# Gated stage of a decoder kernel: order of its gate preparation, issuer of the region fills, and number of payload buffers

### What is the reference?

```python
x = ln(x + L0_attn(x))                    # masked self attention, stage a0
x = ln(x + L0_xattn(x, ctx, ctx))         # gated (mLSTM) stage, below
x = ln(x + L0_ffn(x))                     # ternary linear layer
x = ln(x + L1_attn(x))                    # self attention, three repetitions, a1
x = ln(x + L1_xattn(x, ctx, ctx))         # cross attention, a2
x = ln(x + L1_ffn(x))                     # mixture of 8 experts, top 2

# the gated stage, for each head
log_fg = log_sigmoid(fgate);  cs = cumsum(log_fg)
log_D  = where(mask, cs[s] - cs[t] + igate[t], -inf)
m      = max(log_D, axis=-1)              # the running maxima
C      = (q @ k.T / sqrt(d)) * exp(log_D - m)
h      = (C / (max(|sum(C)|, exp(-m)) + eps)) @ v
out    = multihead_layernorm(h)
```

### What does the change do?

The phases of the preparation are ordered anew: `v` and `cum` in slot 2, `a` and `m` in slot 3. In slot 2 PE takes `v` ahead of `ml_mix` and `cum` behind it; in slot 3 `a` ahead of it and `m` behind. `lf` moves on DVE from slot 1 to slot 2. ACT copies `v` out in slot 2, behind `ml_out`. SyncE issues the 66 fills once the inputs are loaded. A third payload buffer lies in the memory of `dd`, which the gated stage no longer needs by then.

```diff
-NPAY = 2
+NPAY = 3
-ML_AT = {NT - 1: ["x", "pre"], NT: ["cum", "a"], NT + 1: ["m", "v"]}
+ML_AT = {NT - 1: ["x", "pre"], NT: ["v", "cum"], NT + 1: ["a", "m"]}
-MP = ["x", "pre", "cum", "a", "m", "v"]
+MP = ["x", "pre", "v", "cum", "a", "m"]
-MSLOT = {(0, 1): "x", (1, 0): "pre", (2, 0): "cum", (2, 1): "a", (3, 0): "m", (3, 1): "v"}
+MSLOT = {(0, 1): "x", (1, 0): "pre", (2, 0): "v", (2, 1): "cum", (3, 0): "a", (3, 1): "m"}
-        dd = sb("dd", [96, 2, 2, CW])
+        dall = sb("dall", [P, 4 * CW])
+        dd = dall[0:96, :].rearrange("p (u s k) -> p u s k", u=2, s=2)
-        pay = early[:, 0:2 * NPAY * TPC * ROW].rearrange("p (s u t k) -> p s u t k", s=2, u=NPAY, t=TPC)
+        one = 2 * TPC * ROW
+        pay = [ap.rearrange("p (s t k) -> p s t k", s=2, t=TPC) for ap in (early[:, 0:one], early[:, one:2 * one], dall[:, 0:one])]
...
+            # SyncE, behind the last load
+            fill_t = xg.rearrange("(p k r) c -> k p (r c)", p=P, r=4)
+            sp.wait_ge(zeroed_rest, N_REST)
+            for k in range(N_FILL):
+                sp.dma_start(fill_t[k], filler[:, :]).then_inc(G["filled"], 16)
...
             # ScalarE, gated stage
             for n in range(NT):
                 c, i = divmod(n, TPC)
-                for k in range(n * N_FILL // NT, (n + 1) * N_FILL // NT):
-                    fill(k)
                 ml_decay(n)
                 if n:
                     ml_out(n - 1)
                 if c + 1 < NCH:
-                    for ph in (("x",), ("pre",), (), ("m", "v"))[i]:
+                    for ph in (("x",), ("pre",), ("v",), ("m",))[i]:
                         ml_prepare(c + 1, 1 - c % 2, ph)
...
             # VectorE, gated stage, behind prod
+                    if more and i == 2:
+                        ml_prepare(c + 1, 1 - u, "lf")
                     for k in range(2):
                         if more and (i, k) in MSLOT:
                             ml_prepare(c + 1, 1 - u, MSLOT[i, k])
-                    if more and i == 1:
-                        ml_prepare(c + 1, 1 - u, "lf")
```

More of the change, by code:

```diff
@@ L307, in decoder @@
         gT = sb("gT", [P, 2 * P])
-        gxT = early[:, 2 * NPAY * TPC * ROW:2 * NPAY * TPC * ROW + CW]
+        gxT = early[:, 4 * TPC * ROW:4 * TPC * ROW + CW]
         tmp = sS[:, 2, :].rearrange("p (u k) -> p u k", u=2)
@@ L434, in decoder @@
             "x_norm", "x_kept", "gap", "exp", "top", "total", "pos", "meta",
-            "sent0", "sent1", "filled", "w_in", "dve",
+            "sent0", "sent1", "sent2", "filled", "w_in", "dve",
             "xt", "xt_up", "h1", "sil", "h2", "hid", "ht", "ht_up", "y", "y_up", "var", "rstd", "shift", "normed", "stored")}
@@ L465, in _ @@
                 sp.dma_start(dst[:, :], src).then_inc(w_in, 16)
-            sp.dma_start(dd[:, :, :, :].rearrange("p u s k -> p (u s k)"), ml_d).then_inc(w_in, 16)
+            sp.dma_start(dall[0:96, :], ml_d).then_inc(w_in, 16)
             sp.dma_start(scl[:, 0:1], ffn_s).then_inc(w_in, 16)
@@ L613, in send @@
                     g.wait_ge(G["x_kept"], c + 1)
-                g.indirect_dma_start(xg[:, :], bass.IndirectOffsetOnAxis(idx[w][:, k:k + 1], 0), pay[:, s, w, t, :], None,
+                g.indirect_dma_start(xg[:, :], bass.IndirectOffsetOnAxis(idx[w][:, k:k + 1], 0), pay[w][:, s, t, :], None,
                                      bounds_check=NEXP * REGION - 1, oob_is_err=False).then_inc(G[f"sent{w}"], 16)
@@ L687, in gate @@
                     for t in range(TPC):
-                        mm = pe.transpose(psX[:, t * P:(t + 1) * P], pay[:, 0, c % NPAY, t, 0:P], ident)
+                        mm = pe.transpose(psX[:, t * P:(t + 1) * P], pay[c % NPAY][:, 0, t, 0:P], ident)
                 elif ph == "gl":
@@ L992, in item @@
                     act.copy(gxT, psX[:, :]).then_inc(A["mix_free"], 1)
-                    act.copy(pay[:, 1, c % NPAY, :, 0:P], pay[:, 0, c % NPAY, :, 0:P]).then_inc(G["x_kept"], 1)
+                    act.copy(pay[c % NPAY][:, 1, :, 0:P], pay[c % NPAY][:, 0, :, 0:P]).then_inc(G["x_kept"], 1)
                     return
@@ L1104, in ml_out @@
                 act.copy(sums[:, c % 2, t, :], psV[:, 0:264]).then_inc(M["ctx_done"], 1)
-            fill_t = xg.rearrange("(p k r) c -> k p (r c)", p=P, r=4)
-            def fill(k):
-                act.dma_start(fill_t[k], filler[:, :]).then_inc(G["filled"], 16)
             for n in range(NT):
                 c, i = divmod(n, TPC)
-                for k in range(n * N_FILL // NT, (n + 1) * N_FILL // NT):
-                    fill(k)
                 ml_decay(n)
@@ L1274, in ranks @@
                 dve.tensor_copy(idx[c % NPAY].rearrange("p (s t) -> p s t", s=2), pos).then_inc(G["pos"], 1)
-                dve.tensor_copy(pay[:, :, c % NPAY, :, P:P + 1].bitcast(U32),
+                dve.tensor_copy(pay[c % NPAY][:, :, :, P:P + 1].bitcast(U32),
                                 moc[:, M_ID:M_ID + 2 * NT].bitcast(U32).rearrange("p (s n) -> p s n", s=2)[:, :, bass.ts(c, TPC)].unsqueeze(3))
@@ L1279, in ranks @@
                 g_chain.link(dve.reciprocal(best, least))
-                dve.tensor_copy(pay[:, 0, c % NPAY, :, P + 1:P + 2], best.unsqueeze(2))
-                dve.tensor_tensor(pay[:, 1, c % NPAY, :, P + 1:P + 2], best.unsqueeze(2), gap[u].unsqueeze(2), ALU.mult).then_inc(G["meta"], 1)
+                dve.tensor_copy(pay[c % NPAY][:, 0, :, P + 1:P + 2], best.unsqueeze(2))
+                dve.tensor_tensor(pay[c % NPAY][:, 1, :, P + 1:P + 2], best.unsqueeze(2), gap[u].unsqueeze(2), ALU.mult).then_inc(G["meta"], 1)
             def g_norm(c):
@@ L1288, in g_norm @@
                     n = c * TPC + t
-                    ins = dve.tensor_scalar(pay[:, 0, w, t, 0:P], xres[:, n, :], mv[:, n, 0:1],
+                    ins = dve.tensor_scalar(pay[w][:, 0, t, 0:P], xres[:, n, :], mv[:, n, 0:1],
                                             rstd[:, bass.ts(n, 1)], ALU.subtract, ALU.mult)
```

### What did one profiled run look like?

How to read it: one execution, slowest core, us unless ns; L and a number is a source line. 1 busy time by engine, 2 the same in 40 slices (tenths; PEclk the granted TensorE clock), 3 DMA queues, 4 the chain that set the end, 5 groups by cost and what they waited for, 6 DMA issues and landing times.

```text
span 1277.1 us, 39378 instructions
## 1 busy us (share of the span) xinstructions
PE 1044.7 (82%) x16327; PEld 744.1 (58%) x16327; DVE 790.1 (62%) x2013; ACT 599.1 (47%) x888; POOL 640.3 (50%) x595
## 2 busy tenths in 40 slices
PE   5889888989895357999989998999998733999990
PEld 2556566666674234666666666666665632888870
DVE  1556574455653874777787887787777732555445
ACT  4565643434331005766746665566556300344334
POOL 4555440243336534666548575756767433444443
PEclk9999976665656557999999999999999855999995
DMA  7010001222212000000000000000002001111117
GB/s 211 19 36 19 3 2 68 90 79 93 84 68 76 0 1 2 3 3 3 3 3 18 5 16 7 13 9 11 11 12 94 11 21 48 58 57 57 56 37 198
DMA packets 47303, 51.22 MB, mean 40 GB/s; under 512 B 5556, under 2 KB 35765, under 8 KB 46790
## 3 DMA queue, kind: packets, MB, share of 16 engines
q1 hardware_dynamic: 33304, 22.66, 6.4%
q10 hardware_dynamic: 9504, 17.58, 3.6%
q0 software_dynamic: 4320, 8.47, 1.9%
HBM read 20.55 MB, written 28.58 MB: 38 GB/s over the span
## 4 chain that ended last, share of the span: by engine, by line
PE 51%; DVE 22%; ACT 10%; issue 9%; POOL 6%; DMA 1%; SPq 0%; ACTq 0%; DVEq 0%; POOLq 0%
PE psS L950 7%; PE psT L777 6%; PE psS L767 5%; PE psV L792 4%; DVE small L1298 4%; PE psV L964 4%; POOL sS L578 3%; PE psX L731 3%; PE psV L798 3%; ACT sS L1037 3%; DVE rec L1304 3%; PE psS L754 2%; ACT kv L1028 2%; PE psX L679 2%; PE psT L957 2%
## 5 line engine op out<-in xcount | busy, mean ns | idle before, releaser
L578 POOL TENSOR_TENSOR sS<-sS,small 128x512 f32<-128x512 f32 x320 | 327.1, 1044 | 271.0 <-DVE small L1298 270.2
L1298 DVE TENSOR_REDUCE small<-sS 128x16 f32<-128x1024 f32 x160 | 194.8, 1217 | 146.2 <-ACT sS L1037 145.7
L1037 ACT COPY sS<-psS 128x1024 f32<-128x1024 f32 x160 | 162.3, 1014 | 156.9 <-PE psS L767 156.6
L777 PE MATMUL psT<-cst,sS 128*128 128x128 f32 x1280 | 182.4, 288 | 0.7 <-ACT PT L1042 0.7
L777 PEld LDWEIGHTS psT<-cst,sS 128*128 128x128 f32 x1280 | 143.9, 146 | 62.9 <-issue 55.4
L1042 ACT ACTIVATE PT<-psT 128x1024 f32<-128x1024 f32 x160 | 164.8, 1030 | 13.4 <-PE psT L777 13.4
L1304 DVE RECIPROCAL rec<-psV 128x128 f32<-128x128 f32 x160 | 152.0, 950 | 16.1 <-PE psV L798 15.6
L792 PE MATMUL psV<-PT,kv 128*32 128x64 f32 x5120 | 108.5, 227 | 19.9 <-DVE q L1305 14.5
L657 POOL DMA_INDIRECT yg<-kv x71 | 68.9, 970 | 107.3 <-DVE kv L1541 105.4
L767 PE MATMUL psS<-kv,q 32*64 32x256 f32 x2560 | 114.4, 414 | 2.9 <-ACT q L1031 1.9
L792 PEld LDWEIGHTS psV<-PT,kv 128*32 128x32 f32 x5120 | 82.7, 113 | 49.0 <-issue 37.6
(11 more groups left out here) (200 smaller groups left out, 1738.8 us busy)
## 6 DMA issues: line engine op xcount, KB each, us to landing
xg<-filler ACTq DMA_DIRECT2D x66, 260.0 KB, 2.4
kv<-xg SPq DMA_DIRECT2D x71, 65.0 KB
kv<-in_w_e SPq DMA_DIRECT2D x1, 2736.0 KB, 10.5
xs<-in_x SPq DMA_DIRECT2D x8, 256.0 KB, 3.0
vm<-in_ctx SPq DMA_DIRECT2D x8, 256.0 KB, 3.4
ctxT<-yg SPq DMA_DIRECT2D x8, 256.0 KB, 4.1
sS<-yg SPq DMA_DIRECT2D x8, 256.0 KB, 5.0
out<-xres SPq DMA_DIRECT2D x8, 256.0 KB, 2.7
```

The source lines that it names most:

```text
L578: g.tensor_tensor(p, p, spread(rmax[n % 3][:, 8 * h:8 * h + 8].unsqueeze(2), [P, 8, SEQ]), ALU.subtract).then_inc(A["shifted"], 1)
L777: mm = pe.transpose(psT[:, j * P:(j + 1) * P], sS[:, n % 4, j * P:(j + 1) * P], ident)
L1037: act.copy(sS[:, n % 4, :].rearrange("p (i k) -> p i k", i=ROWS), sS_bank[:, :, 0:256]).then_inc(A["copied"], 1)
L1298: dve.tensor_reduce(rmax[n % 3], sS[:, n % 4, :].rearrange("p (h k) -> p h k", h=16), AX.X, ALU.max).then_inc(A["peak"], 1)
```

### How long did it take before?

| what | value |
|---|---|
| time, median of 3 | 1273.42 us |
| the profiled execution: its time, its span | 1279.0 us, 1277.1 us |
| busy: PE, DVE, ACT, POOL | 1044.7, 790.1, 599.1, 640.3 us |
| mean granted clock of PE, share of full speed | 0.845 |
| region fills, issued by ACT | 66, 260.0 KB each, 2.4 us from issue to landing |
| gated stage, waits 200 to 415 us: POOL L628 for DVE L1418 | 103.7 us, 7 times |
| the same: DVE L1341 (`lf`) for ACT L1067 | 18.4 us, 7 times |
| slot 3 at 292.92 us: logits, then scores, on PE | 3.56 us to the end of the scores |
| DVE work of phase `a`, at 293.32 us | 2.9 us to its end |
| last indirect send starts, last phase's loads begin | 1068.96 us, 1071.37 us |

### What happened to the run time?

Change in run time: +1.2%.

The changed kernel takes 1289.86 us (median of 6 runs, 1282.76 to 1292.43) where the kernel before takes 1273.05 us (6 runs, 1270.58 to 1276.87). The ratio is 1.0122, with a 95% interval of 1.0093 to 1.0150: slower by 1.2%, or 16.8 us.

A forecast was written before the change was run, and what follows sets the result against it. It took each gated chunk as a closed loop through POOL's power, 25.6 us; 1273.4 + 19 (order) - 10 (third buffer) gave about 1282 us, predicted as 1281.5 us, range 1269 to 1292.

The forecast's parts named there:

- ScalarE's copies behind the mix: In slot 2, `cum` needs psX, which ACT frees with four copies (1.3 us) standing behind its copy of the mix.
- The wait that was removed: DVE's `lf` wait for ACT, 18.4 us in seven chunks, goes; most doesn't come back, as the product needs ACT's exponential.
- The length of a chunk: Gated chunk: 10.8 us to the second product unchanged, then 18 us in place of 14.8; 3.2 us more in five chunks.
- the scores of slot 2: Term in the gated chunk: 1.9 us from the second product to the end of the scores.
- The step that failed: A gated chunk is a closed loop from POOL's power to the next, 25.6 us; the change leaves its first part alone.
- The first two chunks: First two gated chunks lack the POOL loop, so the new order costs about 1.5 us in each.
- The third payload buffer: Takes away DVE's 10.29 us wait for sends; router, ranks and last sends follow in series, so -10 us.
- The fills on SyncE: Fills took ACT's queue while ACT waited; moving them is worth nothing, or a microsecond.
- The sum: Whole kernel: 1273.4 + 19 for the order - 10 for the buffer, about 1282 us.
- The rival: Longer chunks lose PE waits at low clock, order costs 1 us a chunk, buffer wins: 1269 us; no chance of its own.

### Why was the prediction right in its direction and short in its size?

It forecast 1281.5 us, in a range of 1269 to 1292, slower by over 0.5% with a chance of 0.60. The kernel took 1289.86 us, 8.4 us above the forecast and near the upper end of the range.

- **The main cause.** The third tile's slot of the gated preparation (slot 2) became a row of steps of which each waits for the one before: `v`, the values of the context, on TensorE (1.96 us), the mix (1.92 us), ScalarE's copy of the mix and its four copies of the values (1.6 us in all), and only then `cum`, the cumulative sum, for which VectorE stood idle 28.6 us in seven chunks. With this order alone, on the old buffers and fills, the kernel took 1304.11 us against 1274.57 (ratio 1.0195); with the rest of the change alone 1265.84 us (0.9920). With only ScalarE's copies of the values moved ahead of its copy of the mix, the changed kernel came back to 1271.84 us (0.9990). The prediction named this step, ScalarE's copies behind the mix, and it holds.
- **The wait that was removed.** `lf` no longer waits for ScalarE's logarithm (18.4 us in seven chunks before). The forecast that most of it would not come back was right: the next product waits for ScalarE's exponential, which stands behind the logarithm and two table loads of 1.28 us, and in the chunk of the changed kernel from 313.60 us on it waited 1.87 us. The Trainium skill, ScalarE: Activation LUTs, section "What ACT_TABLE_LOAD costs", gives 1283 ns for a load and the trace agrees with its 1.28 us; the page's further 1380 ns of drain for a switch are not seen here, where the logarithm starts 1.30 us after its load does (326.55 and 327.85 us).
- **The length of a chunk.** The forecast was 10.8 us up to the second product plus 18 us behind it (its terms add up to 18.3), 3.2 us more than before. Measured, it is 2.65 us more where part of the chunk has the full clock (28.2 for 25.6 us) and 2.3 us more where all of it has half (31.2 for 28.9 us). As a price of the order alone it was a little too large. As a length it fits only the first kind, with 17.4 us behind the second product; the other has 20.4. There one term is off and the others hold to 0.4 us: the scores of slot 2 end 4.8 us behind the second product (329.18 and 324.38 us), not 1.9 us, since TensorE does the work of slots 0 and 1 at the low clock and is that much later. The 1.9 us came from a chunk in which it did most of slot 0 and the gates at the full clock.
- **The step that failed.** The prediction said that a chunk is a closed loop through GpSimd's power, 25.6 us long, and that the change leaves the first part of it alone. That was so for the chunk it was read from, but already before two of five chunks took 28.9 us, at a granted clock of 0.50, and in the one from 300.51 us on the chain of waits stayed on TensorE through slots 0 and 1. It priced only one kind. In the changed kernel the loop runs over TensorE in both kinds: `m` (the maxima turned back), the logits and scores, the gates, the mixes, `v`, with ScalarE's copies and VectorE's work on the maxima in between. The test is the run in which VectorE took `m` behind the spread, so that GpSimd's power started 0.85 us sooner behind `m`: the chunks stayed at 31.2 and 28.2 us, and the kernel at 1286.73 us. With TensorE in the loop its clock is in it too, and in the profiled executions four of five chunks ran at half the clock where two did before. At 2.95 us each, these two are 5.9 us that no term held.
- **The first two chunks.** 1.5 us each were forecast, 3 in all; the first power of the stage started 4.8 us later, and 8.0 us later in the kernel with the order alone.
- **The third payload buffer.** Right: VectorE's 10.3 us of waiting for sends went, and the third buffer and the fills without the order gave 10 us (ratio 0.9920, 0.9887 to 0.9953, so 6 to 14 us). From the last gated power to the first expert transpose the profiles differ by 12.2 us; about 2 of these are unexplained.
- **The fills on SyncE.** Worth nothing, as forecast, as far as the runs can tell: they were not timed apart from the buffer.
- **The sum.** In the profiles the stage lost 23.4 us against the 19 forecast, and the rest gained 12.2 against 10: a net 11.2 against 9. The medians say 16.8: the profiled execution before, with 1279.0 us, lay 6 us above its median. That the forecast came so near the profiles is in part luck: the two more low-clock chunks (5.9 us) were missing, while the order's own part, 17.5 of the 23.4 us, was put 1.5 us too high and the gain behind the stage 2.2 us too low. The kernel before, timed 25 times on one chip, ranged from 1265.7 to 1282.3 us, and its time goes with TensorE's mean granted clock: 0.854 to 0.860 in the ten runs below 1272 us, 0.838 to 0.846 in the twelve above 1275 us. Chunks of two lengths 3.3 us apart can add up to that spread; that they do was argued, not shown, since chunks were counted in one execution of each kernel.
- **The rival.** It had the low-clock chunks lose waits on TensorE, so that the order would cost 1 us a chunk and the time be 1269 us. TensorE did get to the next chunk sooner: at the low clock its first logits start 2.1 us ahead of GpSimd's power now (342.69 and 344.76 us). But the wait for `cum` is 4.5 us there, and the order cost 2.3 us.

On the clock: the rows show 0.50 or a mix of 0.50 and full speed, which are 1.2 and 2.4 GHz (in the chunk of the kernel before from 274.93 us on, 1.00 from 276.5 to 282.5 us and 0.50 from 284 us on). The Trainium skill, TensorE: Matmul & The Clock Gate, section "What's actually happening", says that the gate has these two levels and follows how busy the engine is. What the runs show is this: with TensorE's waits filled by products that nobody reads, four chunks of five were at 0.56 and not 0.50 (one of five in the changed kernel, two in the kernel with the order alone), and the kernel took 1285.13 us in spite of 0.85 us more in each chunk. The intervals of the two ratios (1.0044 to 1.0122 and 1.0093 to 1.0150) overlap, so the cause of the lower clock stays open; that a low-clock chunk of the changed kernel is 2.95 us longer does not.

### What carries over to other kernels?

Where phases hand one PSUM bank to each other, a phase costs its work on TensorE and also the eviction that frees the bank, with all that stands before the eviction on its engine; look there before moving a phase ahead of a critical one. Taking a wait away gains only up to the next one, and here that next one (ScalarE's exponential behind two table loads) ended at nearly the same time. When a loop is priced, write down every closed path through it and its length at both clocks: a change can hand the pace to a path that had slack, and bring the clock into it.

### What did the runs show of the hardware?

The five gated chunks between the first six powers took one of two lengths in each kernel, to within 0.2 us (25.6 or 28.9 us before, 28.2 or 31.2 us after), and which of them came differed from chunk to chunk of one execution under the same instructions; only the third buffer and the fills without the order had all five alike (25.6 us). The granted clock of the chunk told which: 0.63 or 0.50 before, 0.56 or 0.50 after. So a time that spreads over 16 us in 25 runs can be a count of low-clock chunks. And 17 MB of fills in the first stage cost that stage nothing that can be seen: with the order of before, the first gated power started at 249.38 us with the fills there (289 GB/s between 100 and 150 us) and at 249.36 us without (13 GB/s).
